# GpSimd clears 384 columns of an unread buffer behind each scatter of an attention turn

## The diff under test

A new buffer of 384 bf16 columns is added, 768 bytes in each partition. Behind each scatter GpSimd writes zeros to all of it; nothing reads it. Each clear waits for the clear before it by a semaphore of its own, and signals that semaphore.

```diff
@@ build @@
         free_rows = sb("free_rows", [P, GRP, D])
+        pause = sb("pause", [P, 384], BF16)
@@
         s_scat = sem("s_scat")
+        s_pause = sem("s_pause")
@@ scatter(e, n, t, k) @@
                 out=pages, in_=h2[:, t, :], in_offset=None,
                 out_offset=bass.IndirectOffsetOnAxis(ap=pos_s[:, t * TOPK + k:t * TOPK + k + 1], axis=0),
             ).then_inc(s_scat, 16)
+            wait(e, s_pause, n * NT * TOPK + t * TOPK + k)
+            e.memset(pause[:, :], 0.0).then_inc(s_pause, 1)
```

## The program it belongs to

```python
x = L0_attn_x                                   # (16, 512, 128) f32
h = layernorm(x) * (1 + ca) + sa                # modulation from silu(c) @ wmod, one row per sequence
x = x + ga * attention(h)                       # 16 heads of 8, rope, causal, projection
h = layernorm(x) * (1 + cb) + sb
# mixture of experts: 160 experts, each token goes to its top 8
probs = sigmoid(h @ router_w.T + expert_bias)
top_w, top_idx = top_k(probs, 8)
combine[token, top_idx] = 2.5 * top_w / sum(top_w)
h1 = silu(einsum('th,eih->eti', h, w_gate)) * combine.T[:, :, None]
routed = einsum('eti,ehi->th', h1, w_down)
shared = silu(h @ w_gate_shared.T) @ w_down_shared.T
return x + gb * (routed + shared)
```

## Where the time went without the edit

| | |
|---|---|
| time, median of 3 runs (lowest to highest) | 2038.19 us (2029.89 to 2047.37) |
| the profiled execution's own time | 2035.74 us |
| its span | 2033.7 us |
| PE busy | 1562.7 us, 77% |
| VectorE (DVE) busy | 1184.1 us, 58% |
| GpSimd (POOL) busy | 1019.0 us, 50% |
| ScalarE (ACT) busy | 827.0 us, 41% |
| scatters, L818 | 448, first at 235.7 us, last at 1172.9 us |
| granted PE clock, mean | 0.886 |

### Profiler output for the unedited kernel

One profiled execution on the slowest core, in us unless ns is written; L12 is line 12 of the kernel. 1 busy time (PEld: TensorE's weight loads), 2 busy tenths in 40 slices (PEclk: granted clock), 3 DMA queues, 4 the chain that ended last, 5 costly groups with the idle time before them and its releaser, 6 DMA issues.

```text
span 2033.7 us, 35388 instructions
## 1 busy us (share of the span) xinstructions
PE 1562.7 (77%) x12102; PEld 791.9 (39%) x12102; DVE 1184.1 (58%) x2998; ACT 827.0 (41%) x1717; POOL 1019.0 (50%) x1057
## 2 busy tenths in 40 slices
PE   5568877887778777877876667967888888888875
PEld 2224433443334333333433245644444444444422
DVE  4657876787678757777765535623444443444434
ACT  1046544554455435445544444323334333333421
POOL 2001355655565556555645600066666665667673
PEclk9989888898898779878977788968999998999988
DMA  5595455655555455545542268986777777777632
GB/s 161 175 307 163 141 150 148 171 155 150 149 171 155 142 143 167 143 137 168 164 117 76 81 213 291 325 263 192 243 225 232 226 225 214 238 237 237 213 107 56
DMA packets 264986, 369.70 MB, mean 182 GB/s; under 512 B 41207, under 2 KB 141832, under 8 KB 264680
## 3 DMA queue, kind: packets, MB, share of 16 engines
q1 hardware_dynamic: 214248, 268.81, 45.5%
q0 software_dynamic: 28672, 58.78, 9.6%
q10 hardware_dynamic: 21888, 39.86, 5.3%
HBM read 219.69 MB, written 147.60 MB: 181 GB/s over the span
## 4 chain that ended last, share of the span: by engine, by line
PE 49%; DVE 19%; another core or an unknown queue 11%; issue 11%; ACT 5%; DMA 2%; SPq 1%; ACTq 0%; POOL 0%; DVEq 0%
DVE block_max L598 9%; PE bank L1715 6%; PE bank L743 6%; PE bank L1739 5%; PE bank L1578 4%; PE bank L1594 4%; PE bank L1557 4%; PE bank L569 3%; PE bank L680 3%; PE bank L692 2%; PE bank L452 2%; PE bank L582 2%; ACT prob L707 2%; PE bank L1720 1%
## 5 line engine op out<-in xcount | busy, mean ns | idle before, releaser
L1646 POOL DMA_INDIRECT vh<-results,pos_all x448 | 451.4, 1008 | 356.7 <-DMA results<-v_ext 126.0
L818 POOL DMA_INDIRECT pages<-h,pos_s x448 | 433.3, 967 | 262.0 <-issue 107.5
L598 DVE TENSOR_REDUCE block_max<-bank 128x4 f32<-128x512 f32 x640 | 411.4, 683 | 239.9 <-PE bank L582 106.7
L707 ACT ACTIVATE prob<-bank 128x512 f32<-128x512 f32 x640 | 349.6, 598 | 452.7 <-PE bank L692 233.3
L1733 DVE TENSOR_TENSOR work<-work,bank 128x512 f32<-128x512 f32 x160 | 110.0, 687 | 358.7 <-issue 164.6
L569 PE MATMUL bank<-km,qm 64*128 64x512 bf16 (+3 forms) x1024 | 203.5, 342 | 111.7 <-DVE block_max L598 62.9
L680 PE MATMUL bank<-qe,ke 64*128 64x512 bf16 (+3 forms) x1024 | 174.2, 338 | 89.3 <-issue 45.2
L743 PE MATMUL bank<-prob,v_ext 128*32 128x512 f32 (+3 forms) x2048 | 224.3, 494 | 14.8 <-issue 8.7
L1608 ACT ACTIVATE v_ext<-bank 128x256 f32<-128x256 f32 x254 | 86.8, 385 | 213.6 <-PE bank L1594 97.3
L569 PEld LDWEIGHTS bank<-km,qm 64*128 64x128 bf16 x1024 | 51.9, 97 | 273.3 <-issue 161.3
L1727 ACT ACTIVATE work<-bank 128x512 f32<-128x512 f32 x160 | 96.2, 601 | 142.8 <-PE bank L1715 64.2
(11 more groups left out here) (221 smaller groups left out, 2536.8 us busy)
## 6 DMA issues: line engine op xcount, KB each, us to landing
prob<-wexp SPq DMA_DIRECT2D x448, 96.0 KB
pages<-free_rows SPq DMA_DIRECT2D x38, 1024.0 KB
prob<-pages SPq DMA_DIRECT2D x152, 256.0 KB
results<-v_ext ACTq DMA_DIRECT2D x152, 256.0 KB
qm<-q_stacks SPq DMA_DIRECT2D x64, 256.0 KB
km<-k_stacks SPq DMA_DIRECT2D x64, 256.0 KB
qe<-q_stacks SPq DMA_DIRECT2D x64, 256.0 KB
ke<-k_stacks SPq DMA_DIRECT2D x64, 256.0 KB
```

Source lines behind the costliest of these rows:

```text
L598: e.tensor_reduce(block_max[:, at, :], MX[g % 2][:, :].rearrange("p (k t) -> p k t", t=P), AX.X, ALU.max).then_inc(s_mxd, 1)
L707: e.activation(prob[:, slot, :], ST[g % 3][:, :], ACT.Exp, scale=SCALE).then_inc(s_exa, 1)
L818: e.indirect_dma_start(out=pages, in_=h2[:, t, :], in_offset=None, out_offset=bass.IndirectOffsetOnAxis(ap=pos_s[:, t * TOPK + k:t * TOPK ...
L1646: e.indirect_dma_start(out=y8[:, i, k, :], out_offset=None, in_=results[0:ready(n) * GRP * P, :], in_offset=bass.IndirectOffsetOnAxis(ap=p ...
```

## Measured

Change in run time: -3.1%.

The kernel got faster: 1976.45 us (median of 10 runs, 1970.04 to 1979.84) against 2041.39 us (2029.89 to 2047.37, 10 runs), a ratio of 0.9685 with a 95% interval of 0.9662 to 0.9708. The profiled span fell from 2033.7 to 1972.5 us, at nearly the same mean PE clock (0.886 before, 0.884 after). The attention turns give nearly the whole difference. The activation that closes a sequence's routing (L1136, `h<-bank`) ran from 231.3 to 1122.6 us over 13 turns before, 68.6 us a turn; in the changed kernel it ran from 233.5 to 1064.4 us, 63.9 us a turn. That is 60.4 us of the 61.2.

A forecast was written before the change was run, and what follows sets the result against it. No single engine was taken to bound the attention turns; instruction order ties the engines together. Of the clears' 14.4 us a turn, 2 would get through over 14 turns: 2038 + 28 = 2066 us, likely 2036 to 2100.

The forecast's parts named there:

- The cost of the clears: Attention turns, GpSimd: 448 added clears of about 0.42 us, 0.45 with semaphore wait, 200 us in all, 14.4 a turn.
- Removed or moved: nothing: Whole kernel: the change takes away or moves no work, and only adds one clear behind each of 448 scatters.
- 2038 + 28 us: Whole kernel: 2038 us plus 2 us in each of 14 attention turns, 28 us, gives 2066 us.
- 2 us a turn getting through: Attention turns: five clears delay the second layernorm's power, hence VectorE's normalisation L921, by 2.2 us; 2 counted a turn.
- the strongest way to no slowdown: Attention turns: 18 us GpSimd idle absorbs clears, VectorE's slack before L921 the late power; 2038 us; within 1% chance 0.33.
- GpSimd's slack: GpSimd, each turn: about 18 us idle, 7.7 before the first layernorm's power, the rest before paced scatters.

## Review

### Why the prediction was wrong

**The main cause.** The kernel took 1976.45 us instead of 2041.39. Before, GpSimd issued scatters in runs, 1.26 us from start to start. From about the third scatter of a run on, what PE handed to ScalarE and VectorE mostly arrived only when the run was over. ScalarE's exponentials (`prob`) and VectorE's maxima (`block_max`) read what PE has just computed, and the profile puts their waits down to "remote" when PE's semaphore moved long after the matmul's recorded end: 51 such waits of `prob` (190.7 us) and 30 of `block_max` (89.2 us) in the attention turns. A clear of 384 columns stretches the interval to 1.56 us, and these waits fall to 5 (10.1 us) and 2 (4.8 us). A turn, the stretch that works through one sequence, shrinks from 68.6 to 63.9 us, 60.4 us over 13 turns, where the span fell by 61.2. That it is the interval is shown by what stood behind the scatters instead: a clear of one column, which leaves it at 1.26 us, changed nothing (ratio 0.9996); a sum of 0.47 us, which makes it 1.65 us, removed the late starts as well (ratio 0.9797); and the same 448 clears put in blocks behind every eighth scatter kept the late starts and made the kernel 2.5% slower.

**The cost of the clears was right.** The prediction said 0.42 us for one and about 200 us in all; the trace has 0.44 and 196.9 us. It counted 0.45 us more from scatter to scatter, and it was 0.30, since the gap ahead of a scatter fell from 0.30 to 0.17 us.

**The step that failed was "Removed or moved: nothing".** The prediction took PE's and VectorE's waits as given by the order of the program and asked only what more they would wait for GpSimd. So its sum, 2038 + 28 us, had no term for waits that go away, and that term was larger than all others: a turn got 4.7 us shorter, whatever the clears cost in it. The prediction looked at GpSimd's own waits but not at the two largest waits of ScalarE and VectorE marked "remote", on a kernel of one core, where nothing remote exists. 190.7 + 89.2 us of them, 280 us in about 13 turns, were there to be asked about. As they overlap on two engines, their sum is no forecast of the gain. And the trace before gave a sign of who held them: of the 23 starts of `prob` that were over 3 us late, 22 came 1.0 to 1.7 us after the end of the last of several scatters in a row.

**"2 us a turn getting through" had the wrong place, and its size can't be judged.** The prediction let the clears reach VectorE's normalisation behind the second layernorm's power. There little came: VectorE's wait for that power rose only from 6.4 to 10.0 us over all turns, as the sentence on the strongest way to no slowdown had it. GpSimd's slack did shrink, its wait before the first layernorm's power from 77.9 to 9.5 us. But the lateness came out elsewhere. ScalarE's wait for GpSimd's subtraction of the rotated stack rose from 7.0 us in one wait to 23.0 us in 14, PE's weight loads got a wait for the loads of those stacks (21.4 us, where there was none in the turns before), and ScalarE and VectorE waited 9.7 us until the last sequence's scatters had landed, instead of 0.3. How much of that lengthened a turn was not separated from the gain. It grows with the load, though: with the longer sum behind each scatter the wait for the subtraction was 40.5 us, that for the stacks 44.1 us, and a turn took 65.1 us instead of 63.9.

**What stays open.** Why PE's hand-overs come late is not settled, only when. Other transfers are not needed for it: from 886 to 889.5 us of the kernel before, the packet records show only the scatters' own packets, and `prob` stood still. Whether the scatters' packets themselves play a part was not tried. Not every semaphore was held up: between the time that a `prob` was due and its start, in each of the 23 cases of over 3 us, the scatters' own completions went on being recorded (4 to 18 records). In 19 of them no update by PE was recorded, but these records are incomplete. According to the Trainium skill, "Perfetto Trace Analysis", section "Tensor Engine Instruction (MATMUL, LD_WEIGHTS)", a matmul's end in a trace is estimated, and its semaphore moves only when PSUM, the memory for PE's results, has acknowledged the bytes. The trace fits this as far as it goes: the recorded ends and the hand-overs stood up to 6 us apart. The trace can't tell whether the results or only the signals were late. The runs between are not explained either: clears of 288 columns (1.48 us from scatter to scatter) made the kernel 1.0% faster with 68 late starts of 146.4 us in sum, and clears of 192 columns (1.41 us) gained nothing with 54 of 115.7 us.

### What to carry to other kernels

Before adding up what a change costs, explain the largest waits that the profile can't put down to anybody; on one core "remote" is a question, not an answer. Engines that share no data can still be tied: if several indirect DMAs follow each other closely on GpSimd, set the late starts of PE's consumers beside the runs. If they match, try to space the DMAs and scan the interval finely: here 1.41 us brought nothing, 1.48 a third of the gain, 1.56 the most, and 1.65 less again (a turn of 65.1 us instead of 63.9), with longer waits for GpSimd on the other engines.

### What the runs showed of the hardware that was not expected

- While GpSimd issued indirect DMAs every 1.26 us, PE's hand-overs to ScalarE and VectorE came up to 6 us late; in one such stretch PE itself took work from ScalarE 0.06 us after it was ready. Of the `prob` due in the first 2.5 us of a run of four or more, 3 of 65 started over 1 us late, of those due later in it 46 of 66. At 1.56 us the late starts fell from 57 to 15, at 1.65 us to 3.
- A clear of one column (0.12 us) behind each scatter was free: the interval stayed at 1.26 us. Longer ones added about their length less 0.13 us: 0.27 us gave 1.41, 0.35 gave 1.48, 0.44 gave 1.56.
- In the kernel before, a scatter that nothing disturbed had its first packet 0.58 us after the recorded end of its issue, 1.54 us after its start, and its last 0.89 us after the end. The shortest interval tried that cured most of the waits, 1.56 us, lies just above 1.54 us; that the two belong together was not tried. The Trainium skill, "DMA: Bandwidth & Descriptors", section "Anatomy of one DMA — SWDGE (gpsimd) path", puts most of the fixed time of about 2 us of a DMA on GpSimd's path into the wait for the write's receipt; no run here shows the receipt by itself.
